# Low parts of the probabilities one step sooner, and VectorE's small jobs in the fourth and first step of a head

### What does this kernel compute?

```python
xn = _layernorm(x, axis=-1)
...
q = rmsnorm(xn @ q_a_w.T, q_a_ln_w) @ q_b_w.T          # 16 heads, 128 + 64 (rotary) features
c_kv, k_rope = split(xn @ kv_a_w.T, [64])              # latent keys and values, 64 + 64
kv = rmsnorm(c_kv, kv_a_ln_w) @ kv_b_w.T
...
scores = jnp.einsum('bhqd,bhkd->bhqk', q_full, k_full) * SCALING
scores = jnp.where(causal, scores, jnp.finfo(scores.dtype).min)
attn = jax.nn.softmax(scores, axis=-1)
s = jnp.einsum('bhqk,bhkd->bhqd', attn, v) ... @ o_w.T
g = _silu(ffn(xn))
return x + s * g
```

### What was edited?

The low parts are made by VectorE one step sooner: the piece of 768 columns in the second step of the next head and not in its third, the piece of 512 in the third and not in the fourth. The flips of the latents move from first steps to fourth steps, so that VectorE's part of them falls in first steps and no longer in second ones. The scaling of the query latents moves on VectorE from first to fourth steps, the two halves of the gate from second to fourth steps, the two halves of the output from second steps to a first and a fourth.

```diff
-LAG_H, LAG_L = (4, 5), (6, 7)
+LAG_H, LAG_L = (4, 5), (5, 6)
 
 MIXED_TURN, PROJECT = 20, (24, 28)
-LATENT_STEPS, FLIP_STEPS = (9, 17, 25, 33), (20, 28, 36, 40)
-
-LAG_Q = 3
-TANH_STEP, GATE_STEPS, OUT_STEPS = 44, (49, 53), (17, 21)
+LATENT_STEPS, FLIP_STEPS = (9, 17, 25, 33), (23, 31, 39, 43)
+
+LAG_Q = 2
+TANH_STEP, GATE_STEPS, OUT_STEPS = 44, (47, 51), (20, 23)
```

### What did one profiled run look like?

The page is one execution under the profiler, slowest core; times in us unless marked ns, Lnnn a source line. Parts: engine busy times, 40 slices in busy tenths (PEclk is TensorE's granted clock), DMA queues, the critical chain, the costliest instruction groups (busy, mean ns, idle before and its releaser), DMA issues.

```text
span 974.9 us, 26297 instructions
## 1 busy us (share of the span) xinstructions
PE 943.2 (97%) x9099; PEld 850.2 (87%) x9099; DVE 870.1 (89%) x2301; ACT 779.9 (80%) x2209; POOL 551.0 (57%) x760
## 2 busy tenths in 40 slices
PE   5999999999999999999999999999999999999997
PEld 4888888988899889898889898989889898989886
DVE  5979788676889999999999999999999999999996
ACT  3455445544999999999999999999889999999894
POOL 4324343720685588459746964796488559845500
PEclk9999999999999999999999999999999999999999
DMA  9576864500877967786787678777966786777794
GB/s 315 186 246 208 237 212 141 158 23 1 160 115 143 183 110 142 154 166 110 152 159 151 120 144 180 128 130 148 176 118 142 151 167 111 155 123 144 131 174 96
DMA packets 400532, 146.55 MB, mean 150 GB/s; under 512 B 342673, under 2 KB 394769, under 8 KB 400401
## 3 DMA queue, kind: packets, MB, share of 16 engines
q1 hardware_dynamic: 399488, 144.49, 69.5%
q10 hardware_dynamic: 912, 0.39, 0.1%
HBM read 45.48 MB, written 16.78 MB: 64 GB/s over the span
## 4 chain that ended last, share of the span: by engine, by line
PE 88%; DVE 8%; issue 2%; DMA 1%; ACT 0%; DVEq 0%; SPq 0%; ACTq 0%
PE bank L262 24%; PE bank L288 15%; PE bank L1355 10%; PE bank L926 9%; PE bank L909 8%; PE bank L1335 7%; PE bank L294 6%; PE bank L1316 3%; PE bank L1301 3%; DVE probs L1213 2%; DVE split L1245 2%; PE bank L833 1%; DMA x_in<-in_L_attn_hidden_states 1%; PE bank L850 1%; DVE xn L738 1%
## 5 line engine op out<-in xcount | busy, mean ns | idle before, releaser
L1165 ACT ACTIVATE probs<-probs,neg_max 128x128 f32<-128x128 f32 (+3 forms) x512 | 290.5, 567 | 23.2 <-DVE neg_max L1213 22.1
L1213 DVE CUSTOM_DVE_ANT_0 probs<-bank,mask 128x128 f32<-128x128 f32 (+3 forms) x512 | 248.6, 486 | 41.1 <-PE bank L262 29.2
L1245 DVE SCALAR_TENSOR_TENSOR split<-probs,split 128x768 f16<-128x768 f32 x252 | 259.2, 1029 | 0.1
L251 POOL TENSOR_TENSOR q_turn<-q_tok,cos 128x256 f32<-128x256 f32 x120 | 111.6, 930 | 182.7 <-ACT q_tok L1145 179.2
L1174 ACT ACTIVATE split<-probs 128x768 f16<-128x768 f32 x252 | 186.5, 740 | 0.0
L262 PE MATMUL bank<-keyt_h,qt_h 128*128 128x256 f32 (+2 forms) x384 | 146.9, 383 | 10.3 <-DVE neg_max L1213 8.5
L1355 PE MATMUL bank<-lat,turned 128*128 128x64 f16 x3840 | 133.8, 193 | 1.7 <-issue 1.7
L711 ACT ACTIVATE gelu<-bank,b1t 128x512 f32<-128x512 f32 x64 | 44.3, 692 | 111.9 <-PE bank L909 109.7
L262 PE MATMUL bank<-keyt_h,qt_l 128*128 128x256 f32 (+2 forms) x384 | 129.1, 336 | 0.0
L262 PE MATMUL bank<-keyt_l,qt_h 128*128 128x256 f32 (+2 forms) x384 | 129.0, 336 | 0.0
L257 POOL TENSOR_TENSOR q_tok<-q_turn 128x256 f32<-128x256 f32 x120 | 121.9, 1016 | 9.4
(11 more groups left out here) (145 smaller groups left out, 2503.6 us busy)
## 6 DMA issues: line engine op xcount, KB each, us to landing
w_in<-in_L_ffn_w SPq DMA_DIRECT2D x16, 1024.0 KB, 5.9
xs<-xt_scratch SPq DMA_DIRECT2D x28, 256.0 KB, 3.3
x_in<-in_L_attn_hidden_states SPq DMA_DIRECT2D x8, 512.0 KB, 5.0
z_scratch<-z SPq DMA_DIRECT2D x16, 256.0 KB, 3.4
gate<-z_scratch SPq DMA_DIRECT2D x16, 256.0 KB, 3.3
aside<-in_L_attn_hidden_states SPq DMA_DIRECT2D x16, 256.0 KB, 3.2
out<-gate SPq DMA_DIRECT2D x16, 256.0 KB, 2.6
turned<-split SPq DMA_TRANSPOSE x252, 3.4
```

What stands on the lines that cost most here:

```text
L251: engine.tensor_tensor(q_turn[:, 0], tok, keep["cos"][:, t, :].unsqueeze(1).to_broadcast([P, GH, ROPE]), ALU.mult)
L1165: act.activation(span, span, ACT.Exp, scale=-1.0, bias=neg_max[:, t:t + 1], accum_out=sums[:, h % 2, t:t + 1]).then_inc(s_probs, 1)
L1213: dve.tensor_tensor_reduce(out=probs[:, h % 2, home(t)], in0=score_bank[s % 2][:, 0:N], in1=mask[:, SEQ - N:SEQ], scale=-SCALE, scalar=-NE ...
L1245: dve.scalar_tensor_tensor(split[:, h % 2, 1, cols], probs[:, h % 2, cols], P_SCALE, split[:, h % 2, 0, cols], ALU.mult, ALU.subtract).the ...
```

### How fast was the old version?

| what | value |
|---|---|
| median of 3 runs | 979.77 us |
| profiled execution, its own time | 976.66 us |
| span of its profile | 974.9 us |
| PE busy | 943.2 us (97%) |
| DVE busy | 870.1 us (89%) |
| ACT busy | 779.9 us (80%) |
| POOL busy | 551.0 us (57%) |
| share of PE, DVE in the chain that ended last | 88%, 8% |
| granted TensorE clock | 1.00 |

### What happened to the run time?

The kernel now needs 1.0% less time.

The kernel after takes 969.4 us, the median of 4 runs (969.09 to 970.36), against 979.97 us for the kernel before (4 runs, 978.58 to 981.21). The ratio is 0.9895, with a 95% interval of 0.9883 to 0.9907: 10.6 us faster. The profiled execution of the kernel after took 969.48 us, with a span of 967.7 us.

What follows compares the result with a forecast made beforehand. TensorE was taken to bound the attention, with about 8 us idle to win; about half back gave 979.8 - 4 = 975.8 us, and a little for new short waits made 976.5 us, range 970 to 986.

Steps and rivals of the forecast that it cites:

- mechanism: On VectorE, the 512-column low part, one step sooner, mostly runs ahead of GpSimd's rotation: 0.66 us instead of 1.04 on average.
- some 40 us of busy time: VectorE's predicted saving over all heads, some 0.3 us a head from the low part of 512 columns, off TensorE's path.
- The ceiling: In the attention only TensorE's idle time can be won: about 1.1 us in 100, about 8 us over some 700 us.
- the assumed half: About half of TensorE's 8 us of idle time in the attention was expected back, taking 979.8 to 975.8 us.
- Flips and gates: On VectorE they no longer precede the 512-wide score, probably the waits' source; a 0.66 us low part stands there instead.
- The strongest way to the other side: In the attention, a ring closing at nearly a head's length could make it 992 us; slower by over 0.2% had chance 0.27.
- the ring: ScalarE's exponential, high part, low part and next scores form a loop, holding TensorE up 0.1 us in each of 126 heads.

### Why was the prediction right in its mechanism and wrong in its size?

The main cause: the change takes VectorE's low part of 512 columns (the probabilities minus their float16 high part) out of the time in which GpSimd rotates the queries, into steps that moving the small jobs has made free. Its mean falls from 1019 to 708 ns, VectorE's busy time from 870.1 to 842.4 us, and the bank that TensorE waits for comes free sooner: TensorE's weight loads waited 15.7 us for VectorE before and 7.9 us after. With the small jobs moved, the step of the low parts is worth 7.4 us (976.85 to 969.4). With three quarters of the rotation left out the same step costs 2.8 us (963.99 to 966.74), and the whole change turns from a gain of 10.6 us into a loss of 2.5 us (964.26 to 966.74).

**The direction and the mechanism were right, a row was misread.** The prediction took two low parts of the same shape, 0.66 and 1.23 us, and put the difference down to a GpSimd product begun just before the long one. At the short one a product had begun just before too, and there the product took the loss, 1.29 us instead of 0.74 (lines of VectorE and GpSimd alone):

```profile
604.07 1.29 POOL L252 TENSOR_TENSOR q_turn<-q_tok,sin 128x256 f32<-128x256 f32 x1
604.10 0.66 DVE L1245 SCALAR_TENSOR_TENSOR split<-probs,split 128x512 f16<-128x512 f32 x1
```

So not every start behind a product is slow; one of the two waits for the other. The prediction said that VectorE would lose some 40 us of busy time. It lost 28. The 512-column piece gave back 38.5 us from 260 to 960 us (126.3 to 87.8), as foretold, but the 768-column piece, which the prediction left out, got 3 us longer (129.0 to 132.1). Of 126 such pieces 36 took over 1.1 us after the change, 23 before, every one with a GpSimd instruction under way at its start. Most of the rest is overlap: added up one by one over the whole trace, VectorE's instructions took 37.5 us less, but neighbours overlap in its records, and by 9.8 us less after the change.

**The ceiling was wrong, and this is the step that failed.** The prediction took TensorE's idle time from the busy share of its matmuls, 1.1 us in 100, and from that "about 8 us" as all that could be won, of which it expected half. So it forecast a gain of 3.3 us, and 10.6 were measured. The ceiling itself does not hold: with three quarters of the rotation left out the kernel before took 964.26 us, 15 us less. The matmul rows hide part of every gap, since an instruction waiting behind a modelled end still looks busy: the same 9099 matmuls were busy for 4.5 us less after the change. Read on the weight loads, the same wait was 15.7 us and not 8.0. The change won 7.8 us of it, half, as the prediction had assumed; half of 15.7 instead of half of 8 is the miss in the profiled span. That the assumed half came out is luck: nothing in the rows of before gave it. The weight loads are no exact measure either: with the cut rotation this wait fell by 8.6 us and the span by 12.9 us (974.9 to 962.0). The Trainium skill, page "Perfetto Trace Analysis", section "Identifying the Most-Contended Engine", says that matmul busy time is not a good measure of how close TensorE is to its limit, and that the share of peak arithmetic reached and the busy share of weight loads are to be used instead. This case agrees for the weight loads: from 300 to 900 us matmuls were busy for 98.9% before and 99.6% after, weight loads for 90.3% and 91.3%, while the matmuls run in that stretch grew by 1.6% (6323 to 6424).

**A second part is not in any single trace.** The profiled execution of the kernel before took 976.66 us, 3.3 us less than its median and less than any of its 25 measured runs (977.64 us at the lowest), so a difference of about 3 us lies in executions whose traces are not there. The batches before the change differ among themselves (90.8 to 92.2 us), those after by 0.02 us over five batches; a schedule that depends on who of two engines comes first is likely to vary also from run to run. This is argued, not shown.

**Flips and gates: right that they cost, wrong that moving them was enough.** The prediction held that they would no longer stand ahead of the 512-wide score and that the waits "probably" came from this. The place was right: in batches 1 to 6 of the kernel before all waits for that bank are in five heads, those with flips or gate halves or the heads next to them. But moving the small jobs alone brought only some 3 us (976.85 us), with the gate halves made longer by GpSimd where they landed (779 to 1152 ns). Their worth is another one: they make room for the low part. With the low parts one step sooner and the small jobs left where they were, the kernel took 1000.73 us, 21 us slower than before, although the 512-column low part was already down to 758 ns. With the flips alone put back into the changed kernel it took 980.38 us. In the second and third step of a head VectorE has no time for the low parts and the small jobs both; the 512-wide score comes late, and TensorE waits for its bank.

**The strongest way to the other side: a loss was real, the ring is not shown.** The prediction gave 992 us for a ring of exponential, high part, low part and next scores that would hold TensorE up by 0.1 us in every head. With the low parts alone moved the time was worse than that, 1000.73 us, and the low part did wait 24.6 us for ScalarE's high part. But the weight loads waited only in six of 16 heads, the one with the first flips and the five that follow one with flips or a gate half, 0.36 to 1.05 us in each. A ring in every head would look otherwise. In the changed kernel the wait for the high part is still 15.3 us, and TensorE hardly sees it. The prediction did not see that it was the small moves that decide between the two outcomes.

**Where the change costs.** In the last batch, which has half as many queries to rotate, it is slower: 81.61 us against 80.18 up to the last score. With three quarters of the rotation left out the same shows in the last batch, 81.03 against 79.18 us, and 0.2 us a batch in batches 1 to 5 (90.17 against 89.97).

### What carries over to other kernels?

Where one instruction of an engine has two durations in the same trace, find what runs beside it on the other engines before moving anything, and price the collision by making the neighbour small: that run took 15 us off here, with an engine on which no wait of TensorE in the attention ends. For TensorE's idle time, read the gaps of the weight loads and not the busy share of the matmuls, and know that even these are no exact measure (in that run 8.6 us less of them went with 12.9 us less of span). Moving a large job on a nearly full engine pays only if the small jobs of the steps it lands in move out together with it: here one half of the change alone cost 21 us, the other brought 3, and both brought 10.6.

### What did the runs show of the hardware?

VectorE and GpSimd run one after the other on some pairs of instructions. Of the 126 low parts of 512 columns in the kernel before, 76 took over 0.8 us, and in every one of these a GpSimd instruction was under way when the low part began; after the change it is 8 of 126, again every one with GpSimd under way. VectorE's instruction is not slowed in proportion, it waits for the end of the other: each of the 76 took its 0.66 us and what was left of GpSimd's instruction, less 0.11 us (0.107 to 0.116 us in all 76; 0.111 to 0.114 in the 8). The reverse is seen too: with the low part first, GpSimd's product took 1.05 us instead of 0.74.

It is not every pair, and the order of starts in the records does not always name the loser. In the kernel before, 29 of the 50 short low parts also began with GpSimd under way. In 22 of these GpSimd took the loss although its record starts 0.03 to 0.10 us earlier: one product took 1.29 us instead of 0.74 (with the same lead of 0.03 us another product made the low part wait), and 21 scalings of latents (128x64) took 1.00 us instead of 0.46. Six began in the last 0.10 us of GpSimd's reciprocal root (128x2), and the last one took 0.74 us with 0.34 us of a scaling left. After the change 28 low parts began 0.25 to 0.47 us before the end of that root, and neither instruction took longer (0.66 and 0.73 us), yet in the kernel before 21 of these roots began under 0.01 us behind a low part of 768 columns and took 1.53 us. Why it waits in the one order and holds nothing up in the other is open.

Which of VectorE's instructions suffer is as notable. Those that read both inputs from SBUF did: the low parts, and the gate half, which went from a mean of 779 to 1152 ns in the kernel with the small jobs alone moved. Those with one input in a PSUM bank did not: the queries' low part of 384 columns took 553 ns on average before and after, and no score took over 0.70 us. The Trainium skill, page "SBUF — State Buffer", section "Who interferes with whom", names a pair of ports shared by the two engines as the only cause of contention, an exclusive lock: a VectorE instruction with two SBUF inputs contends with a GpSimd instruction that reads SBUF, and the order of issue decides who blocks. The waits for the neighbour's end, and the instructions with a PSUM input that kept their time, agree with it; the 28 low parts beside the root, which reads SBUF and held nothing up, are what it leaves open.
